# Latent cross-attention, gated experts: float32 scores on two row halves, row work three steps ahead, a new order on every engine

**Profile.** One profiled execution on the slowest core, in us unless ns is written; L12 is line 12 of the kernel. 1 busy time (PEld: TensorE's weight loads), 2 busy tenths in 40 slices (PEclk: granted clock), 3 DMA queues, 4 the chain that ended last, 5 costly groups with the idle time before them and its releaser, 6 DMA issues. The chain is left out here.

```text
span 381.2 us, 8666 instructions
## 1 busy us (share of the span) xinstructions
PE 367.4 (96%) x2574; PEld 334.4 (88%) x2574; DVE 255.3 (67%) x753; ACT 292.8 (77%) x553; POOL 283.5 (74%) x281
## 2 busy tenths in 40 slices
PE   6689999999999999999999999999999999998996
PEld 5378998999999989989989999999999788997996
DVE  5988778777687686786787777777875424334532
ACT  1568888889889889888888888898897734784784
POOL 2787888888888888888888888888887340676374
PEclk9989999999999999999999999999999999999999
DMA  8444234544234443235501101011000000000000
GB/s 270 152 153 130 70 124 134 151 136 131 77 110 152 151 130 109 88 128 151 151 21 41 31 30 41 24 38 41 2 1 2 0 2 0 2 3 1 2 2 14
DMA packets 21317, 28.55 MB, mean 75 GB/s; under 512 B 1443, under 2 KB 16692, under 8 KB 21300
## 3 DMA queue, kind: packets, MB, share of 16 engines
q1 hardware_dynamic: 20432, 27.73, 24.1%
q10 hardware_dynamic: 868, 0.61, 0.5%
HBM read 28.20 MB, written 0.13 MB: 74 GB/s over the span
## 5 line engine op out<-in xcount | busy, mean ns | idle before, releaser
L579 DVE TENSOR_TENSOR e_lo<-e_f,e_hi 128x512 fp32r<-128x512 f32 x98 | 68.0, 694 | 71.3 <-ACT e_hi L441 65.9
L383 POOL TENSOR_TENSOR k_rs<-k_ms,minus_half 128x8 f32<-128x8 f32 x49 | 80.5, 1643 | 33.4 <-DVE k_ms L616 33.4
L448 ACT ACTIVATE e_f<-bank,bias 128x512 f32<-128x512 f32 x98 | 66.6, 680 | 13.3 <-PE bank L838 12.7
L441 ACT ACTIVATE e_hi<-e_f 128x512 fp32r<-128x512 f32 x98 | 61.8, 631 | 1.6
L838 PE MATMUL bank<-q_hi,kT_hi 128*128 128x256 f32 x196 | 55.4, 283 | 0.9 <-DVE q_lo L609 0.9
L387 POOL TENSOR_TENSOR kn<-k_sb,k_rs 128x512 f32<-128x512 f32 x49 | 51.1, 1044 | 6.5
L838 PE MATMUL bank<-q_lo,kT_hi 128*128 128x256 f32 x196 | 55.3, 282 | 0.0
L838 PE MATMUL bank<-q_hi,kT_lo 128*128 128x256 f32 x196 | 54.9, 280 | 0.2 <-DVE kT_lo L621 0.2
L480 ACT ACTIVATE x_hl<-xh 128x382 fp32r<-128x382 f32 x49 | 25.7, 524 | 35.3 <-DVE xh L631 34.7
L853 PE MATMUL bank<-wk_hi,xT 128*128 128x256 f32 x196 | 51.2, 284 | 1.2 <-ACT xT L475 1.2
L853 PE MATMUL bank<-wk_lo,xT 128*128 128x256 f32 x196 | 50.9, 282 | 0.0
(11 more groups left out here) (179 smaller groups left out, 964.0 us busy)
## 6 DMA issues: line engine op xcount, KB each, us to landing
x_in<-in_ctx SPq DMA_DIRECT2D x49, 192.0 KB, 2.4
w<-in_L_attn_W SPq DMA_DIRECT2D x8, 1024.0 KB, 5.9
w<-in_L_ffn_W SPq DMA_DIRECT2D x8, 1024.0 KB, 6.0
w<-in_wkvT SPq DMA_DIRECT2D x1, 512.0 KB, 4.3
w<-in_wlkvT SPq DMA_DIRECT2D x1, 512.0 KB, 5.7
w<-in_wqT ACTq DMA_DIRECT2D x1, 256.0 KB, 4.6
woT<-in_woT ACTq DMA_DIRECT2D x1, 256.0 KB, 6.2
x_nat<-in_x SPq DMA_DIRECT2D x1, 128.0 KB, 2.4
```

The costliest lines, as they stand in the source:

```text
L383: gp.tensor_tensor(k_rs[:], k_ms[:], minus_half[:, 0:2 * H], ALU.pow).then_inc(k_rs_ready, 1)
L441: act.activation(e_hi[:, j], e_f32[:, j], ACT.Copy).then_inc(e_hi_ready, 1)
L448: act.activation(e_f32[:, j], S_BANK[j][:], ACT.Exp, bias=b).then_inc(probs_ready, 1)
L579: dve.tensor_tensor(e_lo[:, j], e_f32[:, j], e_hi[:, j].bitcast(F32), ALU.subtract).then_inc(e_split, 1)
```

**Timings so far.**

- median of 3 runs: 383.26 us (383.13 to 383.93)
- the profiled execution: 383.11 us, span 381.2 us
- busy in the span: TensorE, weight loads: 96%, 88%
- VectorE, ScalarE, GpSimd: 67%, 77%, 74%
- granted TensorE clock, first slice, then: 0.9, later 0.9 or more in every slice

**Task.**

```python
xn = layernorm(ctx, ln_x_g, ln_x_b); ln = layernorm(_layernorm(x), ln_l_g, ln_l_b)
q = ln @ Wq.T
k, v = split(concatenate([xn @ Wkv.T, ln @ Wlkv.T], axis=1))
qn = rmsnorm(q, qn_g) * SCALE; kn = rmsnorm(k, kn_g)        # per head
attn = softmax(where(mask, einsum('bhid,bhjd->bhij', qn, kn), -max))
x = x + (einsum('bhij,bhjd->bhid', attn, v) @ Wo.T + bo)
x = x + experts_top1(_layernorm(x)); x = x + experts_top2(_layernorm(x))
```

**Modification.** The scores of a tile are no longer six fp32r products of 128 x 128 by 128 x 256, but four float32 products of 64 x 128 by 64 x 128: one for each head, on the half of the partitions that holds the head, with the results of the two halves in two banks. The parts q_hi, q_lo, kT_hi and kT_lo are gone, and with them VectorE's subtraction for kT_lo. The low parts of the rows, two subtractions for each pair, move from GpSimd to VectorE. The rows are normalised three steps ahead of their keys and kept in six buffers instead of four. ScalarE makes both exponentials of a pair one after the other, from both banks at once, and their high parts a step later. Each engine goes through its work in a new order. The loops are unrolled over 6 steps, and over 12 on VectorE. The steps ahead of the loops are written out one by one, and some tiles of the tail lie in other buffers.

The diff, cut to its core:

```diff
+KEEP = 6
...
+    with eng.Fori(0, (loop_end - loop_first) // unroll) as turn:
+        for u in range(unroll):
+            step(turn * unroll + (loop_first + u), loop_first + u)
     for s in range(loop_end, last + 1):
         step(s, s)
...
-    LOOP_END = LOOP_FIRST + (NP - 2 - LOOP_FIRST) // RING * RING
+    LAST = NP - 1 + 3
+    LOOP_FIRST = 6
...
+        s_banks = psum("s_banks", [P, 2, 512])
+        bank += [s_banks[:, 0], s_banks[:, 1], psum("bank7", [P, 512])]
...
         mask_f = sb("mask_f", [P, NT])
         bias = sb("bias", [P, NT])
-        q_bd = prep(2, 2 * P)
-        q_hi = sb("q_hi", [P, 2, 2 * P], F32R)
-        q_lo = sb("q_lo", [P, 2, 2 * P], F32R)
...
         x_in = sb("x_in", [P, RING, 2, DC])
...
         e_f32 = sb("e_f32", [P, 2, 512])
         e_hi = sb("e_hi", [P, 2, 512], F32R)
...
+        OWN_BANK = [bank[7], bank[0]]
...
-                if 0 <= r + 1 < NP:
-                    i = s + 1
-                    gp.wait_ge(x_hi_ready, i + 1)
-                    both = x_hl[:, (r + 1) % RING]
-                    gp.tensor_tensor(both[:, :, A_LO], xh[:, (r + 1) % 2, :, 0:P], both[:, :, A_HI].bitcast(F32), ALU.subtract)
-                    gp.tensor_tensor(both[:, :, DC:DC + CX - 1], xh[:, (r + 1) % 2, :, P:ONE],
-                                     both[:, :, P:ONE].bitcast(F32), ALU.subtract).then_inc(x_split, 1)
-
-            step(-2, -2)
-            step(-1, -1)
-
+
+            def step(s, r):
+                rows_rstd(s + 3, r + 3)
+                keys_rstd(s, r)
+                keys_normed(s, r)
...
+            def high_rows(i, r):
+                if 0 <= r < NP:
+                    act.wait_ge(xh_ready, i + 1)
+                    wait_count(act, probs_used, 2 * (i - KEEP) + 2)
+                    act.activation(x_hl[:, r % KEEP, :, 0:ONE], xh[:, r % 2], ACT.Copy).then_inc(x_hi_ready, 1)
...
+            def exponential(i, r, j):
+                if 0 <= r < NP:
+                    act.wait_ge(scores_ready, i + 1)
+                    wait_count(act, e_split, 2 * (i - 1) + j + 1)
+                    tile = 2 * i + j
+                    b = bias[:, tile:tile + 1] if isinstance(i, int) else bias[:, bass.ds(tile, 1)]
+                    act.activation(e_f32[:, j].rearrange("p (a n) -> p a n", a=2), s_banks[:, :, j * 2 * P:(j + 1) * 2 * P],
+                                   ACT.Exp, bias=b).then_inc(probs_ready, 1)
+
+            def high_probs(i, r, j):
+                if 0 <= r < NP:
+                    act.wait_ge(probs_ready, 2 * i + j + 1)
+                    wait_count(act, probs_used, 2 * (i - 1) + j + 1)
+                    act.activation(e_hi[:, j], e_f32[:, j], ACT.Copy).then_inc(e_hi_ready, 1)
+
+            def step(s, r):
+                high_probs(s - 3, r - 3, 0)
+                high_probs(s - 3, r - 3, 1)
+                keys_squared(s, r)
+                rows_T(s + 1, r + 1)
+                keys_copied(s, r)
+                high_rows(s + 2, r + 2)
+                exponential(s - 2, r - 2, 0)
+                exponential(s - 2, r - 2, 1)
+                keys_T(s - 1, r - 1)
...
+            def low_rows(i, r):
+                if 0 <= r < NP:
+                    dve.wait_ge(x_hi_ready, i + 1)
+                    both = x_hl[:, r % KEEP]
+                    dve.tensor_tensor(both[:, :, A_LO], xh[:, r % 2, :, 0:P], both[:, :, A_HI].bitcast(F32), ALU.subtract)
+                    dve.tensor_tensor(both[:, :, DC:DC + CX - 1], xh[:, r % 2, :, P:ONE],
+                                      both[:, :, P:ONE].bitcast(F32), ALU.subtract).then_inc(x_split, 1)
...
+            def step(s, r):
+                if not isinstance(s, int):
+                    dve.wait_ge(x_stats_ready, s + 4)
+                low_probs(s - 3, r - 3, 0)
+                low_probs(s - 3, r - 3, 1)
+                rows_variance(s + 3, r + 3)
+                keys_summed(s, r)
+                low_rows_T(s + 1, r + 1)
+                keys_mean(s, r)
+                low_rows(s + 2, r + 2)
+                rows_stats(s + 4, r + 4)
+                rows_normed(s + 3, r + 3)
...
-            def scores(dst, hi, lo, split_sem, split):
-                for c in range(2):
-                    for k, (a, b) in enumerate(((hi, q_hi), (hi, q_lo), (lo, q_hi))):
-                        if (c, k) == (0, 2) and split is not None:
-                            pe.wait_ge(split_sem, split)
-                        last = pe.matmul(dst[:, c * 2 * P:(c + 1) * 2 * P], a[:, c], b[:, c],
-                                         start=(k == 0), stop=(k == 2))
-                return last
...
+            def head_scores(dst, keys):
+
+                for c in range(2):
+                    for a in range(2):
+                        rows = slice(a * DH, (a + 1) * DH)
+                        last = pe.matmul(dst[a][:, c * P:(c + 1) * P], keys[rows, c], q[rows, c], start=True, stop=True)
+                return last
+
+            def scores(i, r):
+                if 0 <= r < NP:
+                    pe.wait_ge(kT_ready, i + 1)
+                    wait_count(pe, probs_ready, 2 * i)
                     for j in range(2):
...
+                        last = head_scores([s_banks[:, a, j * 2 * P:(j + 1) * 2 * P] for a in range(2)], kT[:, j])
+                    last.then_inc(scores_ready, 1)
...
+            def step(s, r):
+                keys(s, r)
+                rows_T(s + 1, r + 1)
+                scores(s - 2, r - 2)
+                values(s - 3, r - 3, 0)
+                keys_T(s - 1, r - 1)
+                values(s - 3, r - 3, 1)
...
+            rows_T(2, 2)
+            pe.wait_ge(q_ready, 1)
+            pe.wait_ge(own_kT_ready, 1)
+            scores(0, 0)
+            head_scores(OWN_BANK, own_kT).then_inc(own_scores, 1)
+            keys(2, 2)
+            rows_T(3, 3)
+            keys_T(1, 1)
```

More of the change, by code:

```diff
@@ L43, in wait_count, with run_steps @@
     eng.wait_ge(sem, value)
-def run_steps(eng, step, first, loop_first, loop_end, last):
+def run_steps(eng, step, first, loop_first, loop_end, last, unroll):
     for s in range(first, loop_first):
         step(s, s)
-    with eng.Fori(0, (loop_end - loop_first) // RING) as turn:
-        for u in range(RING):
-            step(turn * RING + (loop_first + u), loop_first + u)
+    with eng.Fori(0, (loop_end - loop_first) // unroll) as turn:
+        for u in range(unroll):
+            step(turn * unroll + (loop_first + u), loop_first + u)
     for s in range(loop_end, last + 1):
@@ L85, in sem, with psum @@
             return ctx.enter_context(nc.semaphore(name))
-        bank = [ctx.enter_context(nc.psum_tensor(f"bank{i}", [P, 512], F32)) for i in range(8)]
+        def psum(name, shape):
+            return ctx.enter_context(nc.psum_tensor(name, shape, F32))
+        bank = [psum(f"bank{i}", [P, 512]) for i in range(5)]
+        s_banks = psum("s_banks", [P, 2, 512])
+        bank += [s_banks[:, 0], s_banks[:, 1], psum("bank7", [P, 512])]
         w1 = [sb(f"w1_{l}", [P, E * CL, HID]) for l in range(2)]
@@ L157, in perceiver_block @@
         bias = sb("bias", [P, NT])
-        q_bd = prep(2, 2 * P)
-        q_hi = sb("q_hi", [P, 2, 2 * P], F32R)
-        q_lo = sb("q_lo", [P, 2, 2 * P], F32R)
+        q = sb("q", [P, 2, P])
+        own_kT = prep(2, P)
         e_own = sb("e_own", [P, 512])
@@ L179, in perceiver_block @@
         kn = sb("kn", [P, 2, 2, P])
-        kT_hi = sb("kT_hi", [P, 2, 2, P], F32R)
-        kT_lo = sb("kT_lo", [P, 2, 2, P], F32R)
+        kT = sb("kT", [P, 2, 2, P])
         e_f32 = sb("e_f32", [P, 2, 512])
@@ L184, in perceiver_block @@
         e_lo = sb("e_lo", [P, 2, 512], F32R)
-        own_hi, own_lo = (a[:, 1, 0:2 * P].rearrange("p (c n) -> p c n", c=2) for a in (e_hi, e_lo))
         uT = k_sb
         den_r = sb("den_r", [P, H])
-        o_sb = sb("o_sb", [P, DL])
-        oT = sb("oT", [P, CL, P])
-        x_cur = [sb(f"x_cur{l}", [P, DL]) for l in range(3)]
+        after = x_in[:].rearrange("p r j n -> p (r j n)")
+        o_sb, *x_cur = (after[:, k * DL:(k + 1) * DL] for k in range(4))
+        oT = after[:, 4 * DL:5 * DL].rearrange("p (c n) -> p c n", c=CL)
+        wgtT = after[0:E, 5 * DL:5 * DL + P]
         g_max = sb("g_max", [P, 4])
@@ L208, in perceiver_block, with place @@
         h_hi = [e_hi[:, k].rearrange("p (c n) -> p c n", c=HC) for k in range(2)]
-        h_lo = [a[:].rearrange("p j c n -> p (j c) n") for a in (kT_hi, kT_lo)]
+        h_lo = [xT[:].rearrange("p j c n -> p (j c) n"), sb("h_lo1", [P, HC, P], F32R)[:]]
         U_BANK = [bank[0], bank[1]]
         XT_BANK, K_BANK, KT_BANK = bank[2], bank[3], bank[4]
-        S_BANK = [bank[5], bank[6]]
+        OWN_BANK = [bank[7], bank[0]]
+        def place(h):
+            return (h % 2) * 2 + h // 2
         consts_ready = sem("consts_ready")
@@ L371, in _, with rows_rstd, keys_rstd @@
             power(2, 1)
-            def step(s, r):
-                if 0 <= r + 1 < NP:
[L375 to L380, removed]
```

(251 more changed lines are left out.)

150 lines of the change are left out of this document (19 added, 131 removed).

**Estimate beforehand.** TensorE's stream was taken as the bound: overlapped score products at 0.86 us plus 0.2 us for switches and loads make 1.06 us, 0.36 us less per step, 17.6 us over 49 steps. Forecast 365 us, between 354 and 380.

**Outcome.** New time over old: 0.9859, so faster.

The changed kernel takes 378.12 us (median of 4 runs, 377.68 to 378.48) against 383.36 us of before on the same chip. The ratio is 0.9859, with an interval from 0.9846 to 0.9871: 5.2 us faster.

The account below looks back on a forecast made before the run.

Parts of the forecast that it names:

- TensorE bounds the stage: Attention stage: TensorE busy for all of 100 us, so only shortening its stream in the 5.79 us step moves the end.
- Neighbours on the two halves overlap in float32: Score block: eight float32 products alternating between row halves run at the same time, 0.86 us instead of 1.71 us.
- One float32 product takes 0.214 us: Score products: price from the tail, where 16 passes, two for each product of 128 columns, start within 1.71 us.
- Two switches and unhidden loads at 0.2 us: Score block: estimated 0.2 us added for two full/half array switches and weight loads that may not hide; no row behind it.
- The start saves 1 us: Start of the kernel: fewer splits there may save 1 us.
- The work on the other engines is off the path: Attention step: VectorE loses 0.68 us and gains about 0.67, GpSimd gets lighter, ScalarE fits into 5.4 us; none sets the end.
- The other side: Score block: halves do not overlap in float32, scores take 1.71 us, 0.29 us more per step, 397 us; slower had chance 0.14.

Follow-up runs that it names:

- all 128 partitions: The changed kernel with its eight float32 score products of a pair on all 128 partitions, one after the other in the full array: 401.59 us.

**Why the direction was right and the size was not.**

**The main cause.** The kernel got 5.2 us faster because two float32 score products run at the same time on the two halves of TensorE's rows. It got no more because entering and leaving the half array costs about 0.4 us in every step. The score block takes 1.31 us where it took 1.42 us, 0.11 us less in each of 49 steps, 5.5 us. With the scores in two places of the step, which adds only a second way in and out, the kernel took 397.4 us and its step 6.07 us instead of 5.68, 0.39 us more. With all products on one half it took 423.1 us, against 401.6 us with all of them on the full array, and the step 6.57 us against 6.18, again 0.39 us. Both pairs of runs give the same price for a step.

**TensorE bounds the stage: right.** It was busy for 100 of 100 us before and after. The step followed its stream in every run: 5.68 us in the changed kernel, 6.07 us with two places, 6.18 us with the full array, 6.57 us with one half.

**Neighbours on the two halves overlap in float32: right.** Sixteen passes take 1.16 us from first start to last end on alternating halves, and 1.95 us in the full array. On one half they take 2.05 us. So alternating is what helps, not the smaller product. The Trainium skill, "TensorEngine Tiling (Array Packing)", Key Properties, says that tiles can run loads and products in parallel, and this trace agrees.

**One float32 product takes 0.214 us: a little too small.** The prediction divided the 1.71 us from the first pass of the tail's group to the next product by 16 passes. The last pass had only 0.03 us of that to itself. From first start to last end the group takes 1.95 us, so 15 distances are 1.95 - 0.28 = 1.67 us. A pass takes 0.112 us and a product 0.223 us. Eight of them two by two are 0.90 us and not 0.86, which is 2 us over 49 steps.

**Two switches and unhidden loads at 0.2 us: the step that failed.** The prediction had no row for the way from the full array to the halves and back, with the weight loads that it leaves uncovered, and put 0.2 us on top of the passes. It measured 0.39 us in both pairs of runs, and 1.31 - 0.90 = 0.41 us is what the block of the changed kernel holds beside its passes. With the 0.04 us of the passes the block was forecast 0.25 us too short, 12 us over 49 steps. That is nearly all of the 13.1 us between the forecast of 365 us and the 378.1 us measured. In the timeline this time stands in four places: the first score pass comes 0.20 us after the last transpose instead of 0.11, the second pair of passes 0.21 us after the first, the first value product 0.20 us after the last pair, both instead of 0.11, and the first value product needs 0.34 us to the next start instead of 0.23. The Trainium skill, "TensorEngine Tiling (Array Packing)", Key Properties, says that changing the tiling mode, and not just the tile, drains TensorE. The trace agrees: a load that otherwise starts one product ahead starts together with its own product on both sides of the block.

**The start saves 1 us: wrong, and small.** The whole kernel gained 5.24 us and its 49 steps 49 x 0.113 = 5.54 us (5.793 against 5.680 us), so the rest got about 0.3 us slower. With the score stream of before but everything else of the change the kernel took 384.1 us, 0.8 us above the kernel before. Its step is 0.01 us longer, 0.5 us in all, which leaves 0.3 us again. The start is where TensorE still waits. In the changed kernel row transposes waited 2.7 us for the rows' low parts and other groups another 3.2 us (groups of TensorE from 12 to 33 us):

```profile
L859 PE MATMUL bank<-wk_hi,xT 128*128 128x256 f32 x16 | 4.5, 305 | 1.6 <-ACT k_sb L468 0.9 <-ACT xT L457 0.7
...
L838 PE MATMUL bank<-ident,xh 128*128 128x128 f32 x10 | 3.0, 319 | 2.7 <-DVE x_hl L640 2.7
...
L859 PE MATMUL bank<-wk_hi,xT_lo 128*128 128x256 f32 x8 | 2.4, 295 | 0.7 <-DVE xT_lo L646 0.7
L838 PE MATMUL bank<-ident,kn 128*128 128x128 f32 x8 | 1.3, 280 | 0.9 <-POOL kn L391 0.9
```

In the kernel before the named waits of that stretch were 1.2, 2.1, 0.9 and 0.2 us. The two kernels have not done the same work by 33 us, so the difference of these sums is not the price of the start, which was not tried alone.

**The work on the other engines is off the path: right.** The two subtractions that moved to VectorE took 0.425 and 0.287 us, 0.71 us together where 0.67 was estimated. The prediction took them for a little less than 512 columns, but they are 256 + 126 = 382: the narrow one cost more for each column. VectorE rose from 74 to 85 of 100 us and still waited. Of these 11 us, 7.6 us are the subtraction for e_lo, the low part of the exponentials (24.1 us before and 31.7 us after), which GpSimd held up, as the last part shows. The new order and the rows made three steps ahead took no time out of a step (5.80 us with the score stream of before, 5.79 us in the kernel before), since TensorE had not waited for them.

**The other side: its condition did not hold.** It was that halves do not overlap in float32, with 397 us. The run in which they cannot overlap, all products on one half, took 423 us, so the risk was larger than it was priced: the switches were missing from it.

**What to carry to other kernels.**

Two half-array products side by side take half the time, but the block pays about 0.4 us for getting into the half array and out of it. Gather such products into few long blocks, and count the blocks for each step before counting the passes. Here every other engine had slack, and the new orders and the earlier work gave nothing. In such a case price the bounding engine's stream by the distance between starts, edges included, and compare steps at the same granted clock before whole times.

**What the runs showed of the hardware.**

- A float32 product is recorded as two passes. Of 128 columns each, they start 0.112 us apart in the full array and on one half. On alternating halves two start together and the next two 0.112 us later: eight passes span 0.71 us and sixteen 1.16 us, 0.45 us for four more pairs.
- Way into the half array and out of it: 0.39 us together, at a granted clock of 1.00, in both pairs of runs.
- VectorE's subtraction for e_lo, unchanged in shape, rose from 694 to 906 ns on average. Each slow one ran beside the same neighbour, GpSimd's multiplication of the keys. In the timeline of the changed kernel:

```profile
201.51 1.05 POOL L391 TENSOR_TENSOR kn<-k_sb,k_rs 128x512 f32<-128x512 f32 x1
201.92 1.19 DVE L665 TENSOR_TENSOR e_lo<-e_f,e_hi 128x512 fp32r<-128x512 f32 x1 [0.73 <-ACT e_hi L489]
```

From 60 to 290 us 38 of 81 subtractions took more than 0.76 us, 1.19 us on average. All 38 began while at least 0.50 us of that multiplication was left and ended 0.55 us after it, however much was left; the other 43 took 0.68 us. With all 128 partitions the subtraction came when at most 0.04 us of the multiplication was left, and none took over 0.70 us:

```profile
202.66 1.04 POOL L391 TENSOR_TENSOR kn<-k_sb,k_rs 128x512 f32<-128x512 f32 x1 [0.28 <-PE bank L838]
203.67 0.69 DVE L665 TENSOR_TENSOR e_lo<-e_f,e_hi 128x512 fp32r<-128x512 f32 x1 [1.15 <-ACT e_hi L489]
```

- GpSimd's power for the keys rose from 1643 to 1854 ns. Its cause stays open. Neither engine was on the path.
